# 64-row score matmuls in pairs, key stacks copied within SBUF, and a new order of steps

## The edit

The score matmul of a group of 128 rows and 224 columns becomes two of 64 rows and 112 columns, one for each half of the heads, which write different PSUM banks. The query operand no longer holds zeros for the other half, so it has half the columns. The rows within a half are interleaved by four, by a permutation of the key and query weights, so that one DMA per part and half copies key rows from SBUF to SBUF, without the buffer in DRAM and its store. The value matmuls read the same probabilities from other columns. All steps are laid in a new order; of it only some lines are shown.

```diff
--- before.py
+++ after.py
@@ -31,6 +31,7 @@
 NM = MB * KC
 HALF = P // 2
 PART = 2 * HD
+PARTS = HALF // PART
 PAIR = 2 * N
 GC = 2 * PAIR
 SHIFT = 64.0
@@ -81,7 +82,7 @@
 PACKS = {
     "a": (("xT", PAIRS * P), ("wk", P), ("wv", P), ("wq", P), ("theta", G), ("wr", G), ("wi", G), ("b1", G)),
     "b": (("proj", H * FEAT), ("maskKV", FEAT), ("ident", P), ("WkT", P), ("bk", 1), ("WvT", P)),
-    "c": (("x", PAIRS * D), ("w_out", P), ("WqT", P), ("bq", 1), ("WqS", G * P), ("lo_rows", 1), ("maskA", 4), ("maskM", H), ("maskQ", 4)),
+    "c": (("x", PAIRS * D), ("w_out", P), ("WqT", P), ("bq", 1), ("WqS", G * P), ("lo_rows", 1), ("maskA", 4), ("maskM", H), ("maskQ", 2)),
     "d": (("WoT", P), ("bv", 1), ("W1", FF), ("W2", FF)),
 }
 ROWS = (("b_out", P), ("bo", P), ("b2", P), ("bqS", G * P))
@@ -99,67 +100,68 @@
 
 
 ORDER = """
-    warm.0 ones.0 kq.0 values kfeat.0 exps.0.0 shift.0 shift.1 qfeat.0 weight_halves elu.0.0 elu.0.1 exps.0.1 kq.1 rest.0.0
...
-    S.0.0 M.1.4 V.2.0 M.1.5 V_out.2.0
-    S.0.1 rest.2.0 shift.2 V_out.2.1 M.1.6 V.2.1 rest.2.1
...
-    S.0.8 K_high.3.2 K_full.3.2 M.1.15 M.1.16 PV.0.3 M.1.17 PV.0.4 M.1.18 K.3.2 M.1.19 PV.0.5 M.1.20
...
-    S.1.11 M.2.20 rowmax.2 PV.1.6 PV.1.7 PV.1.8 M.3.0 M.3.1 PV.1.9 place.2 PV.1.10 rest.3.2 qmax.3 placed.2 PV.1.11 O.1 M.3.2
...
+    weight_halves warm.0 shift.0 ones.0 kq.0 values kfeat.0 shift.1 exps.0.0 elu.0.0 kq.1 exps.0.1 exps.1.0 qfeat.0
...
+    S.0.0
+    S.0.1 shift.3 M.1.6 M.1.7 V_out.2.1 lows.1 rest.2.2 V.2.1
...
+    S.0.8 M.1.16 M.1.17 PV.0.4 PV.0.5 M.1.18 M.1.19 K_high.3.2 K.3.2 M.1.20 PV.0.6 PV.0.7 qmax.2 K_full.3.2 M.2.0 M.2.1
...
+    S.1.11 placed.2 PV.1.9 O.1 place.2 PV.1.10 PV.1.11 rest.3.1 M.3.2 M.3.3
...
-    S.2.3 PV.2.0 M.3.7 M.3.8 PV.2.1 PV.2.2 M.3.9 M.3.10
...
+    S.2.3 PV.2.1 copy_z.0 M.3.9 M.3.10 PV.2.2
...
-    S.2.11 diag.3 PV.2.7 placed.3 apply.2 PV.2.8 O.2 place.3 turns.0 sine.0 z.0 PV.2.9 PV.2.10
...
+    S.2.11 PV.2.7 PV.2.8 place.3 rowmax.3 placed.3 PV.2.9 PV.2.10
...
-    S.3.4 ones.3 hidden.0 relu.0 normalise.1 residual_y.1 stats.3
-    S.3.5 PV.3.2 PV.3.3
-    S.3.6 apply.3
...
-    S.3.10 PV.3.7
-    S.3.11 PV.3.8 PV.3.9 PV.3.10 copy_z.1 PV.3.11 stats.4 T.1 copy_x2.1 bias_y.1 apply.4 turns.1 Z.1 Y.1 warm.1 biases.0 z.1
...
+    S.3.4 O.2 hidden.0
+    S.3.5 turns.0 sine.0 O.3 PV.3.2
+    S.3.6 z.0 PV.3.3
...
+    S.3.10 relu.0 PV.3.7
+    S.3.11 PV.3.8 PV.3.9 PV.3.10 PV.3.11 bias_y.1 T.1 Z.1 Y.1 copy_z.1 residual_y.1 biases.0 stats.3 warm.1 apply.3 copy_x2.1
...
 STEPS = [(kind, *map(int, at)) for kind, *at in (name.split(".") for name in ORDER.split())]
 RING_KINDS = ("K", "V", "M", "place", "T", "Z", "Y", "turn_x2")
@@ -250,7 +252,7 @@
         qh = sb("qh", [P, PAIRS, P], F16)
         q_hi, q_st = sb("q_hi", [P, PAIRS, G, P], F16), sb("q_st", [P, PAIRS, G, P], F16)
         q_max = [sb(f"q_max{b}", [P, QW], F16) for b in range(B)]
-        q_diag = [sb(f"q_diag{b}", [P, HQ], F16) for b in range(B)]
+        q_diag = [sb(f"q_diag{b}", [P, HQ // 2], F16) for b in range(B)]
 
 
         c_both = sb("c_in", [P, 2 * S])
@@ -305,9 +307,8 @@
         def shift_row(b, half):
 
             r = HALF * half + 2 * PART
-            return q_diag[b][r:r + 1, :].rearrange("p (g c) -> p g c", g=G)[:, :, half * PAIR:(half + 1) * PAIR]
-
-        k_dram = nc.dram_tensor("k_halves", (B, P, 2, S), F16, kind="Internal").ap()
+            return q_diag[b][r:r + 1, :]
+
 
 
         packed = {key: sem(f"pack_{key}_in") for key in PACKS}
@@ -333,7 +334,7 @@
 
         made = {kind: sem(f"{kind}_made") for kind in RING_KINDS}
         kh_done, k32_done, kl_done, v_done, mx_done = sem("kh_done"), sem("k32_done"), sem("kl_done"), sem("v_done"), sem("mx_done")
-        k_stored, k_stacked = [sem(f"k_stored{b}") for b in range(B)], [sem(f"k_stacked{b}") for b in range(B)]
+        k_stacked = [sem(f"k_stacked{b}") for b in range(B)]
         m_fold, m_cast, placed = sem("m_fold"), sem("m_cast"), sem("placed")
         r_inv, o_ready, oT_done, x2T_sb = sem("r_inv"), sem("o_ready"), sem("oT_done"), sem("x2T_sb")
         y_taken = sem("y_taken")
@@ -377,15 +378,11 @@
                         b = at[0]
                         sp.wait_ge(kl_done, KC * (b + 1))
                         sp.wait_ge(kh_done, NTH["K", b, KC - 1] + 1)
-                        sp.dma_start(k_dram[b], k_hl[b][:, :, :]).then_inc(k_stored[b], 16)
-                        sp.wait_ge(k_stored[b], 16)
                         sp.wait_ge(shift_set[b], 1)
-                        for c, part in ((0, 0), (1, 1), (3, 0)):
+                        for c, part in ((1, 0), (2, 1), (3, 0)):
                             for half in range(2):
-                                to = HALF * half + PART * c
-                                sp.dma_start(k_stack[b][to:to + PART, :, 0:S],
-                                             k_dram[b, HALF * half:HALF * half + HALF, part, :].rearrange(
-                                                 "(g p) s -> p g s", p=PART)).then_inc(k_stacked[b], 16)
+                                sp.dma_start(k_stack[b][HALF * half + c:HALF * half + HALF:PARTS, :, 0:S],
+                                             k_hl[b][HALF * half:HALF * half + HALF, part, :]).then_inc(k_stacked[b], 16)
                     if kind == "store":
                         p = at[0]
                         sp.wait_ge(ln_done[2 * PAIRS + p], 1)
@@ -451,8 +448,8 @@
                         pool.wait_ge(q_st_done, p + 1)
                         q = q_st[:, p, :, SLOT * e:SLOT * e + N].rearrange("p g (o n) -> p g o n", o=1)
                         nc.gpsimd.tensor_tensor(
-                            q_diag[b][:, :].rearrange("p (g h n) -> p g h n", g=G, h=4), q.to_broadcast([P, G, 4, N]),
-                            w("maskQ").rearrange("p (o h e) -> p o h e", o=1, e=1).to_broadcast([P, G, 4, N]),
+                            q_diag[b][:, :].rearrange("p (g h n) -> p g h n", g=G, h=2), q.to_broadcast([P, G, 2, N]),
+                            w("maskQ").rearrange("p (o h e) -> p o h e", o=1, e=1).to_broadcast([P, G, 2, N]),
                             ALU.mult).then_inc(diag_done[b], 1)
 
             @block.scalar
@@ -513,8 +510,7 @@
                         b, r = at[0], 2 * PART
                         act.wait_ge(made["place"], n + 1)
                         act.wait_ge(diag_done[b], 1)
-                        nc.scalar.copy(shift_row(b, 0), ring_bank(("place", b))[r:r + 1, 0:HQ // 2].rearrange("p (g c) -> p g c", g=G)
-                                       ).then_inc(placed, 1)
+                        nc.scalar.copy(shift_row(b, 0), ring_bank(("place", b))[r:r + 1, 0:HQ // 2]).then_inc(placed, 1)
                     if kind == "S":
                         act.wait_ge(s_ready, n + 1)
                         if n >= PBUF:
@@ -735,7 +731,7 @@
                         for half in range(2):
                             line = bank[r + HALF * half:r + HALF * half + 1, 0:HQ // 2].rearrange("p (h n) -> p h n", n=N)
                             for a in range(BLOCKS_A // 2):
-                                nc.tensor.matmul(line[:, a * HEADS_A:(a + 1) * HEADS_A, 0:TOKENS_A],
+                                nc.tensor.matmul(line[:, a::2, 0:TOKENS_A],
                                                  m16[:, b, BLOCKS_A // 2 * half + a:BLOCKS_A // 2 * half + a + 1], ident16[:, :],
                                                  start=True, stop=True)
 
@@ -758,9 +754,10 @@
                         else:
                             pe.wait_ge(p_ready, n - 1)
                         for g in range(G):
-                            last = nc.tensor.matmul(banks[2 * (n % 2) + g // 2][:, g % 2 * GC:(g % 2 + 1) * GC],
-                                                    k_stack[b][:, g, t * KP:t * KP + P], q_diag[b][:, g * GC:(g + 1) * GC],
-                                                    start=True, stop=True)
+                            for half in range(2):
+                                rows_of, cut = slice(HALF * half, HALF * (half + 1)), slice(g * PAIR, (g + 1) * PAIR)
+                                last = nc.tensor.matmul(banks[2 * (n % 2) + half][:, cut], k_stack[b][rows_of, g, t * KP:t * KP + P],
+                                                        q_diag[b][rows_of, cut], start=True, stop=True)
                         last.then_inc(s_ready, 1)
                     if kind == "PV":
                         b, t = at
@@ -775,7 +772,7 @@
                         pe.wait_ge(p_ready, n + 1)
                         for a in range(2):
                             for j in range(G):
-                                first, col = (t * G + j) * VW + a * VW // 2, (j % 2 * 2 + a) * GC + j // 2 * PAIR
+                                first, col = (t * G + j) * VW + a * VW // 2, j // 2 * (HQ // 2) + (j % 2 * 2 + a) * PAIR
                                 last = nc.tensor.matmul(banks[O_BANK][32 * j:32 * j + 32, a * PAIR:(a + 1) * PAIR],
```

(116 more changed lines are left out.)

## What the kernel has to compute

```python
x = layernorm(x + linear_attention(x))       # x: (32, 56, 128), 16 heads of 8
x = layernorm(x + cross_attention(x, ctx))   # ctx: (32, 1500, 128)
x = layernorm(x + ffn(x))                    # 128 -> 512 -> 128, with a sine

def cross_attention(q, ctx):
    qh = heads(q @ Wq.T + bq)                # (b, 16, 56, 8)
    kh = heads(ctx @ Wk.T + bk)              # (b, 16, 1500, 8)
    vh = heads(ctx @ Wv.T + bv)
    attn = softmax(qh @ kh.T / sqrt(8))      # (b, 16, 56, 1500)
    return merge(attn @ vh) @ Wo.T + bo
```

## The kernel as it stood

| | before |
|---|---|
| time, median of 3 runs | 131.47 us (130.54 to 132.13) |
| profiled execution, its own time | 130.86 us |
| its span on the slowest core | 129.0 us |
| PE busy | 118.8 us (92%) |
| VectorE (DVE) busy | 92.5 us (72%) |
| ScalarE (ACT) busy | 80.7 us (63%) |
| GpSimd (POOL) busy | 52.1 us (40%) |
| row maximum (L934), 84 of them | 52.2 us, 671 ns each |
| exponential of a score tile (L523), 48 of them | 42.2 us, 917 ns of one |

### Profiler output for the unedited kernel

One profiled execution on the slowest core, in us unless ns is written; L12 is line 12 of the kernel. 1 busy time (PEld: TensorE's weight loads), 2 busy tenths in 40 slices (PEclk: granted clock), 3 DMA queues, 4 the chain that ended last, 5 costly groups with the idle time before them and its releaser, 6 DMA issues.

```text
span 129.0 us, 3726 instructions; the slowest of 8 cores (123.9 to 129.0 us)
## 1 busy us (share of the span) xinstructions
PE 118.8 (92%) x1487; PEld 82.9 (64%) x1487; DVE 92.5 (72%) x239; ACT 80.7 (63%) x126; POOL 52.1 (40%) x56
## 2 busy tenths in 40 slices
PE   7789999999899899979999999999998999788991
PEld 4556669755475586435776756766667786657680
DVE  3054255899999979674988999989893179954651
ACT  3125726876768997957387885586567889900340
POOL 8900336999697996994900000000090000001101
PEclk9999999999999999999999999999999999985599
DMA  3999920183999469972799189600000000000000
GB/s 80 237 273 324 309 93 5 17 317 145 147 123 133 200 107 128 127 230 55 149 132 246 39 155 130 77 5 0 0 8 0 5 0 5 0 0 5 20 0 20
DMA packets 3954, 13.06 MB, mean 101 GB/s; under 512 B 609, under 2 KB 865, under 8 KB 3938
## 3 DMA queue, kind: packets, MB, share of 16 engines
q1 hardware_dynamic: 3938, 12.83, 46.2%
HBM read 9.62 MB, written 3.20 MB: 99 GB/s over the span
## 4 chain that ended last, share of the span: by engine, by line
PE 46%; DVE 21%; DMA 14%; issue 6%; ACT 4%; POOL 4%; SPq 2%; POOLq 0%; ACTq 0%
DVE mx L934 9%; PE psum L761 8%; PE psum L779 8%; DMA k_stack<-k_halves 7%; PE psum L728 6%; DMA weights_b<-pack_b 4%; PE psum L718 4%; DMA k_halves<-k_hl 3%; DVE c_hl L1045 3%; PE psum L828 2%; PE psum L818 2%; PE psum L621 2%; PE psum L598 2%; PE psum L694 2%; POOL k_hl L431 2%
## 5 line engine op out<-in xcount | busy, mean ns | idle before, releaser
L934 DVE TENSOR_REDUCE mx<-psum 128x1 f32<-128x500 f32 x84 | 52.2, 671 | 6.6 <-PE psum L728 6.1
L523 ACT ACTIVATE early<-psum 125x896 f32<-125x896 f32 x48 | 42.2, 917 | 15.3 <-PE psum L761 10.0
L417 POOL TENSOR_TENSOR rstd<-std,minus_half 128x1 f32<-128x1 f32 x6 | 3.3, 553 | 59.3 <-DVE std L848 59.3
L761 PE MATMUL psum<-q_diag,k_stack 128*128 128x224 f16 x192 | 24.5, 260 | 1.4 <-DVE q_diag L947 0.5
L728 PE MATMUL psum<-k_hl,q_max 32*128 32x500 f16 (+1 forms) x84 | 23.4, 378 | 1.0 <-DVE mx L934 0.6
L761 PEld LDWEIGHTS psum<-q_diag,k_stack 128*128 128x128 f16 x192 | 16.7, 98 | 7.1 <-issue 3.5
L779 PE MATMUL psum<-early,v_ext 125*32 125x112 f32 x576 | 19.0, 263 | 0.2 <-DVE q_st L923 0.2
L431 POOL TENSOR_TENSOR k_hl<-k,k_hl 128x500 f16<-128x500 f32 x12 | 13.5, 1131 | 9.6 <-ACT k L503 9.5
L779 PEld LDWEIGHTS psum<-early,v_ext 125*32 125x32 f32 x576 | 13.2, 109 | 5.0 <-issue 4.3
L728 PEld LDWEIGHTS psum<-k_hl,q_max 32*128 32x128 f16 (+1 forms) x84 | 6.3, 93 | 10.3 <-DVE mx L934 4.5
L496 ACT ACTIVATE k_hl<-psum,weights_b 128x500 f16<-128x500 f32 x12 | 8.1, 678 | 5.7 <-PE psum L694 3.8
(11 more groups left out here) (151 smaller groups left out, 176.0 us busy)
## 6 DMA issues: line engine op xcount, KB each, us to landing
k_stack<-k_halves SPq DMA_DIRECT2D x24, 187.5 KB, 6.1
k_halves<-k_hl SPq DMA_DIRECT2D x4, 750.0 KB, 6.0
c_in<-ctx SPq DMA_DIRECT2D x3, 750.0 KB, 7.8
c_hl<-ctx SPq DMA_DIRECT2D x1, 750.0 KB, 13.3
weights_d<-pack_d SPq DMA_DIRECT2D x1, 576.5 KB, 14.1
weights_c<-pack_c SPq DMA_DIRECT2D x1, 525.0 KB, 9.2
weights_b<-pack_b SPq DMA_DIRECT2D x1, 464.5 KB, 5.6
weights_a<-pack_a SPq DMA_DIRECT2D x1, 328.0 KB, 3.4
```

Source lines behind the costliest of these rows:

```text
L523: nc.scalar.activation(probs[0:KP, n % PBUF, :].rearrange("p (h c) -> p h c", h=2), psum[0:KP, pair:pair + 2, 0:HQ // 2], ACT.Exp, scale=SCALE
L761: last = nc.tensor.matmul(banks[2 * (n % 2) + g // 2][:, g % 2 * GC:(g % 2 + 1) * GC], k_stack[b][:, g, t * KP:t * KP + P], q_diag[b][:, g ...
L934: dve.tensor_reduce(mx[:, b, r * KC + c:r * KC + c + 1], ring_bank(step)[:, 0:CH], AX.X, ALU.max).then_inc(mx_done, 1)
```

## A guess before measuring

Tensor work was taken to bound the first three batches, exponentials the last. 131.5 - 5.0 (tiles) - 0.8 (start) + 0.5 (tail) = 126.2 us, given as 126.8 for VectorE's little slack, between 123.6 and 130.2.

## Timing with the edit

The kernel now needs 4.3% less time.

| | before | after |
|---|---|---|
| time, median | 131.08 us (130.54 to 132.13, 4 runs) | 125.67 us (125.17 to 126.06, 4 runs) |
| ratio after to before | | 0.957, 95% interval 0.948 to 0.967 |
| span of the profiled execution, slowest core | 129.0 us | 123.3 us |
| PE busy, that core | 118.8 us | 113.9 us |
| from first to last exponential (start to start), median of 8 cores | 66.65 us (65.6 to 67.1) | 59.55 us (59.5 to 59.7) |

The account below looks back on a forecast made before the run.

Parts of the forecast that it names:

- The price of a score tile: Score matmuls: a tile falls from 0.38 us to 0.19, plus 0.1 wherever a change of shape is new; 0.09 to 0.19 saved.
- The reason given: Score tile on TensorE: pairs of 64-row matmuls on different rows run side by side, as two 32-row maximum matmuls suggested.
- The sum for the first three batches: 36 score tiles of three batches: 3.4 to 6.8 us saved, entered as 5.0 us.
- its first: First score tile to third batch's last: tensor work sets the pace, maximum reductions close behind; TensorE busy 14.50 to 15.68 of 16 us.
- VectorE was to follow: First three stretches: VectorE, its reductions not made shorter, can follow faster tensor work, as it idles 6.6 us together.
- The last batch is paced by the exponentials: Last batch: exponentials set the pace, so a faster score step saves nothing there.
- The start: First score tile: without the key stacks' DRAM round trip, row maxima set its start, about 1 us sooner; entered as 0.8.
- The tail: Behind the last exponential: some 18 us stay, perhaps 0.5 us longer as VectorE does part of the first pair's last layer.
- The counter-case: Last batch: thinner tensor work lets the granted clock fall, doubling value steps of 0.52 us; about 132 us. No separate chance given.

## Afterwards

### Why the prediction was right, and which of its steps were not

The prediction was 126.8 us with a range of 123.6 to 130.2, and 125.67 us was measured: faster, by 5.4 us where 4.7 were forecast. The main cause of the outcome is that the two row halves of TensorE stream at once. With the 128-row matmuls put back, and the query operand that goes with them, the stretch from the first to the last exponential grew from 59.55 to 63.8 us, and the time was 131.9 us at the median of four runs (128.3 in the quickest); with all eight matmuls of a tile on one row half, to 66.1 us and 132.6 us. The new order is the second cause: with the old one put back alone, the stretch was 63.3 us and the time 129.5 us. By itself, on the kernel before, the new order made the time longer, 134.3 us against 131.5.

That the sum came out within 1.1 us is in part luck. Pairs gave 2.7 us in the first three batches where 5.0 were forecast, the order and the copies of the key stacks within SBUF gave 3.1 there and the last batch 1.3 where nothing was forecast, and the start came 0.7 us later in place of 0.8 sooner; these misses nearly cancel.

**The price of a score tile: right.** It was put at 0.19 us plus 0.1 where the shape changes, from 0.38. The chain after has 0.30 us for one tile and 0.50 for two behind each other, 0.20 each and 0.10 once; with the 128-row matmuls in the same place one costs 0.49, as that 0.10 is paid beside the value matmuls there too. So the saving is 0.19 us beside value matmuls and 0.08 where the neighbours have 128 rows, and a 128-row tile costs 0.38. From the start of a tile's first matmul to that of the next step, the 48 tiles take 20.8 us together with 128 rows and 13.3 in pairs, on a core of each: 0.16 us saved a tile.

The reason given, that neighbouring matmuls on different rows run side by side, was too narrow: with the loops swapped, four on one half and then four on the other, a tile took 0.31 us. The records of such a tile show the eight starts two by two, every 50 ns, the second 10 to 30 ns behind the first, though four in a row were issued on the same rows; in pairs it is up to 20 ns behind, and with all eight on one half each starts 49 ns after the last. The Trainium skill, "TensorE: Matmul & The Clock Gate", section "Part 3: Packing small matmuls — row/col tiling", has matmuls on different row groups run at the same time in one array, and the kernel with all eight on rows 0 to 63 agrees: without the second half a tile takes 0.50 us. It also calls the order of matmuls strict, first in, first out, in start and end. By that the second half could start only once the fourth matmul of the first half had, three steps of 49 ns later (0.39 us for eight on one half), and a tile would take 0.15 + 4 x 0.049 + 0.10 = 0.44 us, an estimate; the measured 0.31 us does not bear this out, and it decides.

**The sum for the first three batches: near in size, wrong in where it came from.** I wrote 36 tiles at 0.09 to 0.19 us, 5.0 us (the lower bound was put at 3.4; 36 times 0.09 is 3.2). At the median of the cores, the stretch from the first exponential to that of the last batch went from 56.0 to 50.2 us, 5.8 less. But the pairs gave only 2.7 of it (52.9 us with the new order, the copies and 128-row matmuls), less than the lower bound; the other 3.1 came from the new order and the copies, to which the prediction gave no term there.

The step that failed is its first, that tensor work sets the pace from the first score tile to the third batch's last, so that what a tile saves arrives. In the second batch row maxima set it, and already in the kernel before. The chain of that batch, on a core of before:

```profile
65.35 4.82 DVE mx L934 x8
...
72.48 4.20 DVE mx L934 x7
```

and on one of after:

```profile
61.90 4.16 DVE mx L931 x7
...
68.37 4.82 DVE mx L931 x8
```

That is 9.0 us in both, at 0.6 us each, which no matmul shortens. With pairs and copies in the old order this batch went from 15.05 to 14.8 us only. VectorE was to follow with 6.6 us of slack, counted over three stretches; in the second batch it had 1.0 us before (busy 14.1 of 15.05) and has 0.5 after (13.4 of 13.9). TensorE is nearly level with it there, busy 13.6 us: with the two loops swapped, the batch is as long and the chain runs through TensorE.

**"The last batch is paced by the exponentials": wrong, worth 1.3 us.** An exponential is recorded with 0.92 us, and twelve of those are more than the 10.6 us that the batch took. ScalarE starts the next one before the last has ended. The exponentials of the last batch after, nine in a row on a core at the full clock (start us, us from the first to the last of the group):

```profile
94.53 7.48 ACT L519 ACTIVATE early<-psum 125x896 f32<-125x896 f32 x9
```

(7.48 - 0.92) / 8 = 0.82 us from start to start; the nearest two starts in any of the kernels are 0.80 us apart, which makes 8.8 us for the batch. The 0.82 us are also what tensor work needs for a score tile and a value step, 0.30 + 0.52 = 0.82 us. With 128-row matmuls it is 0.49 + 0.52 = 1.01 us, and there the same group reads (in brackets the idle time before it, and what ended it):

```profile
98.63 8.66 ACT L519 ACTIVATE early<-psum 125x896 f32<-125x896 f32 x9 [0.46 <-PE psum L757]
```

The last batch was bound by tensor work too: 10.6 us before, 9.6 with pairs and copies in the old order, 9.3 after, 10.9 with 128-row matmuls in the new order.

**The start, 0.8 us sooner for want of the trip to DRAM: wrong in sign.** The first exponential comes 0.7 us later after the first row maximum (20.7 against 20.0 us). The chain after shows what the first score tile waits for now (L724 is a maximum matmul, L714 makes values, L759 is the score matmul):

```profile
37.12 0.18 DVE mrow L936
...
39.05 0.38 PE psum L724
39.43 0.85 PE psum L714 x12
40.31 0.59 ACT v_ext L507
40.90 0.24 issue
41.14 0.57 PE psum L759 x16
```

The new order puts maximum matmuls and a chunk of values of later batches ahead of that tile. With the stacks over DRAM again it starts at the same moment, so their landing time is hidden behind other work. In the kernel before it hardly set the start either. The 9.24 us are on the chain of its slowest core, where the last stack landed 0.2 us before the tile's first matmul; but on three cores it landed 0.5 to 0.8 us before it, the chain runs through row maxima, 6.6 us, and matmuls, and the first exponential comes after the same 20.0 us. With the copies in the old order the first exponential came 19.9 us after the first row maximum, 0.1 sooner.

**The tail, 0.5 us longer: mis-sized.** At the full clock it is 17.2 us before and 17.3 after, from the start of the last exponential. On the slowest core of each profiled execution, which sets the time, it went from 18.8 to 21.8 us. Between these two cores (spans of 129.0 and 123.3 us) 7.0 us less between the exponentials stand against 0.7 us of later start and 3.0 us of tail; the other 2.4 us are an earlier first row maximum, the moment of which differs from core to core in both kernels. What moves it is the granted clock, which falls to half on some cores and not on others. Stretches of the slowest core after (busy us of PE first; the granted clock is the third number from the end):

```profile
104.00:106.00 2.00, 0.91 (x6) 0.50 (x5) 1.97 (x10) 0.22 (x1) 0.00 (x0) 1.00 0.00 0
106.00:108.00 2.00, 1.90 (x12) 1.42 (x13) 1.00 (x5) 0.05 (x1) 0.09 (x1) 1.00 0.00 0
108.00:110.00 2.00, 1.64 (x8) 1.17 (x7) 0.64 (x2) 0.27 (x1) 0.45 (x1) 0.51 0.00 0
110.00:112.00 2.00, 2.00 (x10) 1.71 (x11) 0.72 (x2) 0.10 (x1) 0.00 (x0) 0.50 0.00 0
```

and of a core of the same execution that kept 2.4 GHz:

```profile
104.00:106.00 2.00, 0.81 (x5) 0.44 (x3) 1.57 (x9) 0.27 (x1) 0.00 (x0) 1.00 0.00 0
...
108.00:110.00 2.00, 1.29 (x10) 0.98 (x9) 0.64 (x3) 0.27 (x1) 0.00 (x0) 1.00 0.00 0
```

TensorE was idle for over half of 104 to 106 us on both; the first fell to 1.2 GHz, at 0.50, some 2 to 4 us later, the second did not. The first took 20.8 us from the last exponential's end to its own end, the second 16.4. Why one fell and the other did not is open.

**The counter-case: did not occur in the last batch.** It had the clock fall there, with thinner tensor work. The clock stayed at 1.00 through that batch on both cores, with PE busy 2.00 of 2.00 us from 98 to 102: the batch got shorter and not thinner.

### What to carry to other kernels

A matmul whose moving operand is half zeros by construction (here the query operand) pays for its zeros in columns: split into two row halves it streams both at once, and 0.38 us of a tile became 0.20, plus 0.10 for the change of shape. The gain is that of tensor time only, so look which engine is on the chain in each batch or stage: here, of 0.16 us for each of 48 tiles (7.5 us), 4.2 arrived with the new order, and with the old one 3.3, the copies included. A busy share over a fixed stretch hides this: the second batch of the kernel before was paced by row maxima, and TensorE was busy 14.7 of its 15.05 us. Don't judge an engine's floor by the recorded length of one instruction; take the distance from start to start in the busiest stretch.

### What was unexpected of the hardware

- The two row halves overlap even when four matmuls of one half are issued ahead of the four of the other: 0.31 us for a tile against 0.30 in pairs, and 0.50 on one half.
- A change of matmul shape costs 0.1 us: four 128-row matmuls take 0.38 us among others of 128 rows and 0.49 beside the value matmuls.
- Exponentials of 0.92 us follow each other every 0.82 us on ScalarE, the nearest at 0.80.
- TensorE stood still for up to 3.0 us without a semaphore, until 1.3 to 1.6 us after a 16 KB transfer on the instruction queue had ended, in the new order with the key stacks over DRAM and 128-row matmuls.
- One execution has a tail of 17.3 us on one core and 21.8 on another (from the start of the last exponential), with the same instructions; what is seen to differ is the granted clock, 1.00 and 0.73 over the tail.
